# A mixture-of-experts layer whose results are scattered by token and rank and summed from contiguous reads

**Profile.** The page is one execution under the profiler, slowest core; times in us unless marked ns, Lnnn a source line. Parts: engine busy times, 40 slices in busy tenths (PEclk is TensorE's granted clock), DMA queues, the critical chain, the costliest instruction groups (busy, mean ns, idle before and its releaser), DMA issues.

```text
span 1937.9 us, 27920 instructions
## 1 busy us (share of the span) xinstructions
PE 1526.5 (79%) x10065; PEld 1169.7 (60%) x10065; DVE 937.3 (48%) x2370; ACT 509.1 (26%) x1209; POOL 486.8 (25%) x491
## 2 busy tenths in 40 slices
PE   7678985699999965699969999999659889998000
PEld 3456664599999952366646666667526578886000
DVE  7255565211221238988135456565574334444444
ACT  4214432122222210012113232323213245554000
POOL 2020000211111023323301010101032166663775
PEclk9889996799999976799979999999869999999555
DMA  6940000799989811000000000000066455556332
GB/s 194 262 155 13 13 12 23 306 339 330 329 323 329 326 46 39 22 1 1 1 22 12 1 22 1 12 1 12 12 227 226 145 139 160 161 155 122 113 104 87
DMA packets 111702, 232.29 MB, mean 120 GB/s; under 512 B 11552, under 2 KB 85040, under 8 KB 105296
## 3 DMA queue, kind: packets, MB, share of 16 engines
q1 hardware_dynamic: 94816, 184.75, 27.3%
q0 software_dynamic: 16752, 45.77, 9.3%
HBM read 197.04 MB, written 33.42 MB: 119 GB/s over the span
## 4 chain that ended last, share of the span: by engine, by line
PE 57%; DVE 12%; issue 7%; POOL 3%; DMA 2%; ACT 1%; another core or an unknown queue 0%; POOLq 0%; DVEq 0%; ACTq 0%; SPq 0%
PE bank L139 52%; DVE arena L2129 2%; PE bank L1914 2%; PE bank L1563 2%; POOL arena L2154 1%; DVE arena L164 1%; DMA ys<-arena 1%; DVE arena L184 1%; DVE arena L1359 1%; DVE arena L1725 1%; DMA arena<-xd,arena 1%; PE bank L1049 1%; POOL arena L1267 1%; POOL arena L177 0%
## 5 line engine op out<-in xcount | busy, mean ns | idle before, releaser
L139 PE MATMUL bank<-arena 128*128 128x128 f32 (+10 forms) x8676 | 1370.9, 335 | 155.3 <-issue 27.3
L139 PEld LDWEIGHTS bank<-arena 128*128 128x128 f32 (+5 forms) x8676 | 1026.9, 183 | 464.6 <-issue 315.3
L1989 POOL DMA_INDIRECT arena<-xd,arena x158 | 158.4, 1002 | 198.1 <-PE bank L1914 118.3
L1082 DVE TENSOR_SCALAR arena<-bank,arena 128x128 f32<-128x128 f32 x188 | 52.9, 344 | 272.5 <-PE bank L139 272.5
L177 POOL TENSOR_TENSOR arena<-arena 128x1 f32<-128x1 f32 (+1 forms) x64 | 52.9, 827 | 451.0 <-DVE arena L169 450.6
L1101 POOL DMA_INDIRECT arena<-xd,arena x47 | 45.1, 959 | 294.3 <-PE bank L1049 260.7
L1975 DVE COPY arena<-arena 128x768 f32 x127 | 72.4, 570 | 68.7 <-issue 42.1
L2154 POOL DMA_INDIRECT arena<-ys,arena x96 | 92.1, 960 | 47.7 <-issue 21.4
L1683 POOL TENSOR_TENSOR arena<-arena 128x512 f32<-128x512 f32 x16 | 20.3, 1267 | 305.2 <-DVE arena L1718 305.2
L184 DVE TENSOR_SCALAR arena<-arena 128x256 f32<-128x256 f32 x160 | 60.0, 426 | 63.0 <-issue 35.9
L1649 ACT ACTIVATE arena<-arena 128x512 f32<-128x512 f32 x64 | 40.3, 630 | 186.3 <-DVE arena L1737 186.3
(11 more groups left out here) (207 smaller groups left out, 1300.4 us busy)
## 6 DMA issues: line engine op xcount, KB each, us to landing
arena<-in_bank SPq DMA_DIRECT2D x47, 2052.0 KB, 8.8
ys<-arena SPq DMA_DIRECT2D x174, 128.0 KB, 3.3
arena<-kd SPq DMA_DIRECT2D x16, 1024.0 KB, 9.9
arena<-in_bank SPq DMA_DIRECT2D x8, 1536.0 KB
arena<-in_banka SPq DMA_DIRECT2D x31, 256.0 KB
arena<-in_ctx SPq DMA_DIRECT2D x8, 512.0 KB, 4.0
xd<-arena SPq DMA_DIRECT2D x8, 512.0 KB, 2.9
ysa<-arena SPq DMA_DIRECT2D x31, 128.0 KB
```

What stands on the lines that cost most here:

```text
L139: return t.matmul(o, l, r, start=start, stop=stop, skip_group_check=True)
L1082: h = v.tensor_scalar(h_ring[i % 3][:, (4 + m) * 128:(5 + m) * 128], banks[b][:, m * 128:(m + 1) * 128], sbc(w_ring[i % 5], 4100 + m), 0.0 ...
L1989: p.indirect_dma_start(x2_ring[n % 6], None, xd1, bass.IndirectOffsetOnAxis(ap=idx[:, i:i + 1], axis=0)).then_inc(x2_land[n % 6], 16)
```

**Starting point.**

- time, median of 3 runs: 1939.57 us (1937.32 to 1942.18)
- profiled execution: its time, its span: 1939.7 us, 1937.9 us
- mean granted clock of TensorE in it: 0.893
- PE busy: 1526.5 us (79%)
- DVE busy: 937.3 us (48%)
- ACT busy: 509.1 us (26%)
- POOL busy: 486.8 us (25%)
- POOL, 158 gathers of token rows (L1989): 158.4 us
- POOL, 96 gathers of result rows (L2154): 92.1 us
- DVE, 96 multiply-adds of result rows (L2129): 46.4 us

**Computes.**

```python
topidx = top 6 of 32 experts (groups masked);  tw = normalised scores * 0.2
eo     = (silu(x @ w_gate[e]) * (x @ w_up[e])) @ w_down[e]      # 256 -> 128 -> 256
routed = sum over the 6 ranks k of tw[:, k] * eo[topidx[:, k]]
shared = (silu(x @ shared_w_gate) * (x @ shared_w_up)) @ shared_w_down
lg     = topidx[:, 0] // 2                                       # one of 16 anchors
anchor = (silu(x @ a_gate[lg]) * (x @ a_up[lg])) @ a_down[lg]    # 256 -> 64 -> 256
out    = layernorm(x + routed + shared + 0.1 * anchor)
```

**Modification.** The results are no longer stored in tile order. Each tile's 128 rows are scattered by an indirect transfer of GpSimd to a place that belongs to the token (`ysa`, 2048 rows) or to token and rank (`ys1`, 6 rows for each token); rows of padding get an index out of range (`FAR`) and are left out. The routing's products therefore carry the token's number plus one, and for the experts they are kept apart by rank, in two banks, from which VectorE computes the indices `gidx` and `sidx`. Anchors and experts are one list of steps with no barrier between them. The anchors' sums are read back by four contiguous transfers. At the end SyncE reads `ys1` by 16 contiguous transfers of 768 KB into the memory of the expert weights; ScalarE makes diagonal matrices of four ranks' weights, TensorE adds these four ranks with them in PSUM, VectorE adds the two others, the PSUM bank and takes the norm, and GpSimd has the power of the norm alone. The ring of gathered rows grows from 6 to 8 buffers, that of results from 4 to 5.

```diff
+            if KK < 6:
+                if "sidx" in o:
+                    first = o["bufs"][0][:, 0:NT]
+                    v.tensor_scalar(first, banks[b][:, 0:NT], 0.0, 1.0 * FAR, ALU.is_equal, ALU.mult).then_inc(vstep.up(), 1)
+                    v.wait_ge(vstep.sem, vstep.n)
+                    v.scalar_tensor_tensor(o["sidx"].bitcast(I32), banks[b][:, 0:NT], -1.0, first, ALU.add, ALU.add).then_inc(vstep.up(), 1)
+                v.tensor_scalar(o["gidx"].bitcast(I32), banks[b][:, 0:NT], 1.0, 0.0, ALU.subtract, ALU.max).then_inc(bank_free[b], 1)
+                v.wait_ge(bank_free[b], n + 1)
+            else:
+                part, rank, tok = o["bufs"][0][:, 0:6 * NT], o["bufs"][1][:, 0:NT], o["bufs"][1][:, 128:128 + 3 * 128]
+                b2, n2 = U["rows2", no]
+                v.wait_ge(bank_full[b2], n2 + 1)
+                for i in range(2):
+                    v.tensor_scalar(part[:, i * 3 * NT:(i + 1) * 3 * NT], banks[i][:, 0:3 * NT], 0.0, None, ALU.is_gt).then_inc(vstep.up(), 1)
+                v.tensor_reduce(tok[:, 0:NT], view(banks[b], 0, [[1, NT], [NT, 3]]), AX.X, ALU.add).then_inc(bank_free[b], 1)
+                v.tensor_reduce(tok[:, 128:128 + NT], view(banks[b2], 0, [[1, NT], [NT, 3]]), AX.X, ALU.add).then_inc(bank_free[b2], 1)
+                v.wait_ge(vstep.sem, vstep.n)
+                v.tensor_tensor(view(part, 0, [[NT, 6], [1, NT]]), view(part, 0, [[NT, 6], [1, NT]]), view(cc("iota"), 1, [[1, 6], [0, NT]]), ALU.mult).then_inc(vstep.up(), 1)
+                v.wait_ge(bank_free[b], n + 1)
+                v.wait_ge(bank_free[b2], n2 + 1)
+                v.tensor_tensor(tok[:, 0:NT], tok[:, 0:NT], tok[:, 128:128 + NT], ALU.add).then_inc(vstep.up(), 1)
+                v.wait_ge(vstep.sem, vstep.n)
+                v.tensor_scalar(o["gidx"].bitcast(I32), tok[:, 0:NT], 1.0, 0.0, ALU.subtract, ALU.max).then_inc(rows_done, 1)
+                v.tensor_reduce(rank, view(part, 0, [[1, NT], [NT, 6]]), AX.X, ALU.add).then_inc(vstep.up(), 1)
+                v.tensor_scalar(tok[:, 256:256 + NT], tok[:, 0:NT], 0.0, 1.0 * FAR, ALU.is_equal, ALU.mult).then_inc(vstep.up(), 1)
+                v.wait_ge(vstep.sem, vstep.n)
+                v.scalar_tensor_tensor(rank, tok[:, 0:NT], 6.0, rank, ALU.mult, ALU.add).then_inc(vstep.up(), 1)
+                v.wait_ge(vstep.sem, vstep.n)
+                v.scalar_tensor_tensor(o["sidx"].bitcast(I32), rank, -7.0, tok[:, 256:256 + NT], ALU.add, ALU.add).then_inc(rows_done, 1)
+                v.wait_ge(rows_done, 2)
...
-        ys1 = nc.dram_tensor("ys1", [NT1 * 128, 256], F32, kind="Internal").ap()
-        ysa = nc.dram_tensor("ysa", [NTA * 128, 256], F32, kind="Internal").ap()
+        ys1 = nc.dram_tensor("ys1", [2048 * 6, 256], F32, kind="Internal").ap()
+        ysa = nc.dram_tensor("ysa", [2048, 256], F32, kind="Internal").ap()
...
-        y2_ring = [old[:, 2048 + i * 256:2304 + i * 256] for i in range(4)]
-        x2_ring = [score[:, i * 256:(i + 1) * 256] for i in range(6)]
+        y2_ring = [old[:, 2048 + i * 256:2304 + i * 256] for i in range(4)] + [alloc(256)]
+        x2_ring = [score[:, i * 256:(i + 1) * 256] for i in range(6)] + [b2r, rows[:, 512:768]]
...
+            for n in range(NTA + NT1 + 9):
+                if n < NTA:
+                    yield "route", n
+                for u, d in (("dn", 7), ("mu", 6), ("gu", 5), ("cw", 4), ("tr", 3), ("wl", 1), ("ga", 0), ("sc", 8)):
+                    i = n - d
+                    if 0 <= i < NTA + NT1 and (u != "cw" or i >= NTA) and (u != "wl" or i < NTA):
+                        yield u, i
...
+                if (n - 50) % 5 == 0 and 0 <= (n - 50) // 5 < 16:
+                    yield "aa", (n - 50) // 5
 
         def steps_i():
-            for n in range(19):
-                for u, d in (("scale", 3), ("sum", 2), ("take", 0)):
+            for n in range(18):
+                for u, d in (("weigh", 0), ("sum", 1), ("scale", 2)):
...
+            for u, c in steps_i():
+                if u == "weigh":
+                    t.wait_ge(blocks_in[c][0], blocks_in[c][1] + 16)
+                    t.wait_ge(weighed, c + 1)
+                    b, k = use(("sum", c), c % 4)
+                    t.wait_ge(bank_free[b], k)
+                    for kk in range(4):
+                        h = mm(t, banks[b][:, 0:256], diag[c % 2][:, kk * 128:(kk + 1) * 128], WB[:, c * 1536 + kk * 256:c * 1536 + kk * 256 + 256], kk == 0, kk == 3)
+                    h.then_inc(bank_full[b], 1)
...
+            for c in range(16):
+                if c >= 2:
+                    b, k = U["sum", c - 2]
+                    a.wait_ge(bank_full[b], k + 1)
+                for kk in range(4):
+                    h = a.activation(diag[c % 2][:, kk * 128:(kk + 1) * 128], ident, ACT.Copy, scale=sbc(tw6, 6 * c + kk))
+                h.then_inc(weighed, 1)
...
+            held = {}
+            v.wait_ge(an_added, 16)
+            for u, c in steps_i():
+                xx = xblock(c)
+                if u == "sum":
+                    for kk in (4, 5):
+                        v.wait_ge(blocks_in[c][0], blocks_in[c][1] + 16)
+                        v.scalar_tensor_tensor(xx, WB[:, c * 1536 + kk * 256:c * 1536 + kk * 256 + 256], sbc(tw6, 6 * c + kk), xx, ALU.mult, ALU.add).then_inc(added, 1)
+                        v.wait_ge(added, 2 * c + kk - 3)
+                    b, k = U["sum", c]
+                    v.wait_ge(bank_full[b], k + 1)
+                    v.tensor_tensor(xx, banks[b][:, 0:256], xx, ALU.add).then_inc(bank_free[b], 1)
+                    v.wait_ge(bank_free[b], k + 1)
+                    held[c] = norm_stats(v, 1, lambda i: xx)
+                elif u == "scale":
+                    if c >= 3:
+                        v.wait_ge(o_out[c % 3], 16 * (c // 3))
+                    norm_scale(v, held[c], 1, lambda i: xx, lambda i: xt2_ring[c % 3]).then_inc(out_done, 1)
+
+        def gpsimd_experts(p):
             b, k = U["rows", 1]
             p.wait_ge(bank_free[b], k + 1)
             for u, n in steps_g():
+                o, i = (ra, n) if n < NTA else (r1, n - NTA)
                 if u == "ga":
-                    gpsimd_tile(p, u, n)
-
-        def sync_anchors(s):
+                    if n == NTA:
+                        p.wait_ge(rows_done, 2)
+                    if n >= NX:
+                        b, k = U["tr1", n - NX]
+                        p.wait_ge(bank_full[b], k + 1)
+                    p.indirect_dma_start(x2_ring[n % NX], None, xd1, bass.IndirectOffsetOnAxis(ap=o["gidx"].bitcast(I32)[:, i:i + 1], axis=0)).then_inc(x2_land[n % NX], 16)
+                elif u == "sc":
+                    b, k = U["dn", n]
+                    p.wait_ge(bank_free[b], k + 1)
+                    to, last = (ysa, 2047) if n < NTA else (ys1, 12287)
+                    p.indirect_dma_start(to, bass.IndirectOffsetOnAxis(ap=o["sidx"].bitcast(I32)[:, i:i + 1], axis=0), y2_ring[n % NY], None, bounds_check=last, oob_is_err=False).then_inc(y2_out[n % NY], 16)
+            for u, c in steps_i():
+                if u == "sum":
+                    norm_rstd(p, 1)
...
-                if u == "sum":
-                    v.wait_ge(an_added, c + 1)
-                    for kk in range(6):
-                        i = 6 * c + kk
-                        base = 4 if i % 12 < 8 else 0
-                        v.wait_ge(y6_land[i % 12], 16 * (i // 12 + 1 + base))
-                        if kk:
-                            v.wait_ge(y6_added, i)
-                        v.scalar_tensor_tensor(xx, y6[i % 12], sbc(tw6, i), xx, ALU.mult, ALU.add).then_inc(y6_added, 1)
-                    v.wait_ge(y6_added, 6 * c + 6)
-                    held[c] = norm_stats(v, 1, lambda i: xx)
-                elif u == "scale":
-                    if c >= 3:
-                        v.wait_ge(o_out[c % 3], 16 * (c // 3))
-                    norm_scale(v, held[c], 1, lambda i: xx, lambda i: xt2_ring[c % 3]).then_inc(out_done, 1)
-
-        def gpsimd_experts(p):
-            posa, pos1 = ra["posi"].bitcast(I32), r1["posi"].bitcast(I32)
-            for u, n in steps_h():
-                if u == "ag":
-                    if n >= 2:
-                        p.wait_ge(an_added, n - 1)
-                    p.indirect_dma_start(ag[n % 2], None, ysa, bass.IndirectOffsetOnAxis(ap=posa[:, n:n + 1], axis=0)).then_inc(ag_land[n % 2], 16)
-                elif u == "ga":
-                    gpsimd_tile(p, u, n)
-            for j in range(4):
-                p.wait_ge(y2_out[j], 16 * len(range(j, NTA + NT1, 4)))
-            for u, c in steps_i():
-                if u == "take":
-                    for kk in range(6):
-                        i = 6 * c + kk
-                        if i >= 12:
-                            p.wait_ge(y6_added, i - 11)
-                        p.indirect_dma_start(y6[i % 12], None, ys1, bass.IndirectOffsetOnAxis(ap=pos1[:, i:i + 1], axis=0)).then_inc(y6_land[i % 12], 16)
```

(189 more changed lines are left out.)

83 lines of the change are left out of this document (14 added, 69 removed).

**After the run.** The edit cost 3.8% of the run time.

The changed kernel takes 2015.89 us (median of 9 runs, 2003.08 to 2022.67), against 1939.84 us for the kernel before on the same chips. The ratio is 1.0383, with a 95% interval of 1.0354 to 1.0411: slower by 3.8%. The profiled execution is at the fast end of that, 2005.0 us with a span of 2003.1 us; 65.2 us more than the span of before.

A forecast was written before the change was run, and what follows sets the result against it. TensorE was taken to bound the expert stage and GpSimd the last sums, with GpSimd's two transfers above TensorE's pace after the change; -75 - 12 - 7 + 82 + 3 = -9 us, forecast 1932 us, range 1905 to 1967.

The forecast's parts named there:

- GpSimd's own time: Expert stage: a gather and a scatter per tile, 2 x 1.255 = 2.51 us, above TensorE's pace.
- The mechanism: Expert stage and last sums: two transfers per tile exceed TensorE's pace, on the path; sums lose their 96 gathers.
- The sums: Last sums: about 50 us and 6 for the first block, 75 us less than before.
- A block of 128 tokens: Last sums: VectorE some 3 us a block, TensorE about 2 us at full clock, instead of 8.05 us.
- the price of the expert tiles: Expert stage: 127 tiles at 2.51 us instead of 1.87, +82 us.
- The old pace: Expert stage of the kernel before: 1.87 us per tile on average.
- The bound of one engine: Expert stage: GpSimd's 2.51 us for two transfers, taken as the time of each of 127 tiles.
- The refill saved by the missing barrier: Between anchors and experts: the barrier and the refill behind it go, some 12 us less.
- the loss in the last anchors: End of the anchors: the last seven anchors lose 3 us.
- The drain behind the last gather: End of the expert stage: the drain gets about 7 us shorter.
- The way named for the other side: Expert stage: TensorE at 0.50 clock for half the tiles, 3.1 us each, 1972 us; chance of slower overall 0.39.
- A scatter that costs 0.2 us more than a gather: Expert stage: 0.2 us more of GpSimd per scatter would do nearly the same as the lower clock's 1972 us.

**Why the prediction was wrong.**

The prediction was 1932 us, with 1905 to 1967 as its range (its terms add up to 9 us less than 1939.6, which is 1930.6); the kernel took 2015.89, against 1939.84 before.

**The main cause.** GpSimd must issue two indirect transfers for each of the 127 expert tiles, a gather of token rows and a scatter of result rows, and can't keep the pace that TensorE had. The experts' stage grew from 242 to 387 us. The two take 2.60 us (1.28 + 1.32), where a tile took 1.75 us between gathers in the kernel before (220.7 us for 126 steps, from 1548.8 to 1769.5). Three runs that compute something else, and serve to time it, show this. With the experts' scatters replaced by plain stores of SyncE, in tile order, the kernel took 1855.4 us. With the experts' gathers replaced by plain loads and the scatters kept it took 1841.3 us. Either transfer taken off GpSimd gives back 155 to 175 us, so it is their number, not their kind. With the scatters issued but writing nothing it took 2022.5 us, so it is the issuing of them, not the data. GpSimd's own time explains 0.85 us of each tile's loss (2.60 - 1.75), 107 us for 126 steps; some 50 us more are waits that come with it, and of these the cause is open (below).

**The mechanism was right.** The prediction said that two transfers per tile are above TensorE's pace, that this lies on the path to the end, and that the last sums, which no longer gather six rows per token by GpSimd, get shorter by more than half. All three hold.

**The sums were sized well.** They were put at 75 us less; they took 66.0 instead of 147.0, 81 less. A block of 128 tokens was put at about 3 us and takes 2.58.

**The term that failed is the price of the expert tiles**, +82 us by the prediction. From the first expert gather to the last the kernel before took 220.7 us and the changed one 378.8 (1539.6 to 1918.4), which is +158. The 76 us between the two are three errors of unlike size:

- The old pace was taken as 1.87 us, an average over the whole stage that holds its filling and draining. Between gathers it was 1.75. That is 126 x 0.12 = 15 us.
- GpSimd's own time was put at 2 x 1.255. Alternating, a gather takes 1.28 and a scatter 1.32: 126 x 0.09 = 11 us.
- The bound of one engine was taken as the pace of the stage. GpSimd at 2.60 us leaves TensorE idle a third of the time, but the tiles came every 3.01 us between gathers. 126 x 0.4 = 51 us went to waits of GpSimd, most of them for ScalarE's eviction of the tile that it is to scatter. This is the largest error: the prediction left no room for it in its sum.

The small terms hardly matter. The refill saved by the missing barrier and the loss in the last anchors were put at -12 and +3 us together; the first expert gather came 9.2 us earlier, 3.4 us of them already at the first anchor gather. The drain behind the last gather was put at 7 us less and is 2.8 less. The profiled executions add up: -9 + 158 - 3 - 81 = 65 us, the difference of their spans.

**The way named for the other side was a lower clock**: TensorE at 0.50 for half of the tiles, and 1972 us. The clock did fall, to 0.87 in the stage, about 101 of 387 us at the low level. But where it was 1.00, from 1850 to 1925 us, the scatters still went out only every 2.86 us, against 2.93 over the stage; and with two added matmuls per tile the clock was 0.96 and the kernel took 2025.7 us, though these matmuls have a price of their own. By the first of these the fall of the clock is worth some 9 us here (an estimate, 126 x 0.07), not the 40 that this case gave it. A scatter that costs 0.2 us more than a gather was named beside it; it costs 0.04 to 0.07 more (1.32 against 1.28 and 1.25). The time came out above even this case.

**What stays open** is why the eviction that GpSimd waits for comes late, 0.33 to 0.4 us per tile. With one transfer per tile on GpSimd the loop is back at TensorE's pace (one scatter every 1.66 us), and with two the waits stay: at the high clock, with scatters two steps later and eight result buffers (2007.5 us, ratio 1.0358 against 1.0383, intervals overlapping), and with VectorE's copies of weights cut to a third (2025.3 us). The trace shows where they sit. The rows are from late in the stage, at the high clock. ACT is ScalarE's eviction of a tile's down product (its last matmul, 128 to 256 values), POOL the scatter behind it; each row of PE begins with the two records of the next tile's down product, and the other eight are another tile's first products:

```profile
1868.94 0.38 ACT L2042 ACTIVATE arena<-bank 128x256 f32<-128x256 f32 x1 [0.25 <-remote]
1869.46 1.90 PE L140 MATMUL bank<-arena 128*128 128x256 f32 x10 [1.06 <-ACT arena L2042]
1870.12 1.02 POOL L2126 DMA_INDIRECT ys<-arena  x1 [0.61 <-issue]
1871.85 0.38 ACT L2042 ACTIVATE arena<-bank 128x256 f32<-128x256 f32 x1 [0.21 <-remote]
1872.37 1.65 PE L140 MATMUL bank<-arena 128*128 128x256 f32 x10 [0.79 <-issue]
```

All down products use one PSUM bank, `use(("dn", n), 6)`, so TensorE can start the next one only when ScalarE has evicted the last. Product and eviction therefore take turns. In this stretch one turn takes 2.91 us (1871.85 - 1868.94), which is the pace, and GpSimd waits 0.3 us per tile for the eviction. Averaged over the 110 tiles between 1570 and 1900 us, the eviction starts 1.90 us after the product's last record does, lasts 0.38, and the next product's last record starts 0.71 us after its end. In the kernel before these were 0.70, 0.38 and 0.70. So all of the difference lies between product and eviction, though ScalarE was busy only 32% of the stage. What holds the eviction back no run shows, and none gave the down products a second bank.

**What to carry to other kernels.**

Before work is moved to an engine that looks a third idle, take its start-to-start time per tile in the loop, add the new work, and compare it with the loop's pace: here 1.28 + 1.32 against 1.75 us, 127 times, against 81 us won once at the end. A scatter of 128 rows cost its issuer the same whether it wrote them or not, so count the instructions that are issued on the loop's bounding engine, not the bytes: here 96 gathers behind the loop were cheaper than 127 scatters in it. And when a loop changes its bounding engine, take the new engine's own time as a floor; here the measured pace was 13% above it (2.93 against 2.60).

**What the runs showed of the hardware.**

- A scatter of 128 rows of 1 KB holds GpSimd for 1.32 us from start to start, a gather for 1.28 between scatters and 1.25 behind another gather. The record of a scatter whose every index is out of range is as long as that of one that writes 128 rows (median 1019 and 1018 ns).
- TensorE's granted clock was 1.00 over the whole stage of 222 us when it was busy 94% of it, 0.94 at 96% in another run, and 0.87 when busy 67%, in stretches at either level; two added matmuls per tile (busy 82%) brought it to 0.96, and won no time.
- 12.6 MB read in 16 contiguous transfers of 768 KB kept up with sums that take 2.58 us per block; the window of the sums shows 223 GB/s at a DMA share of 0.56.
